# Four cross-attention layers and their feed-forward stages: earlier loads and splits, a feed-forward by tiles, a router beside the base product

### Which function is being tuned?

```python
x = x + tanh(g_xattn[0]) * attn0(layernorm(x), ctx, ...)      # 32 heads, 8 groups, biases
x = x + tanh(g_ffn[0])   * ffn0(layernorm(x), ...)
x = x + tanh(g_xattn[1]) * attn1(layernorm(x), ctx, ctx, ...) # rope, causal
x = x + tanh(g_ffn[1])   * ffn1(layernorm(x), ...)
x = x + tanh(g_xattn[2]) * attn2(layernorm(x), ctx, ...)      # keys: ctx and x, head size 96
x = x + tanh(g_ffn[2])   * ffn2(layernorm(x), ...)
x = x + tanh(g_xattn[3]) * attn3(layernorm(x), ctx, ...)      # rms norm of q and k
x = x + tanh(g_ffn[3])   * ffn3(layernorm(x), ...)

def ffn0(x):
    tern_w = where(abs(weight) < 0.1, 0, sign(weight))
    y = (x @ tern_w.T + bias) * scale
    y = (y - mean(y)) * rsqrt(var(y) + eps) * ln_gamma + ln_beta
    return round(tanh(y / quant_scale) * 127) / 127

def ffn1(x1):   # w_up, w_down: 4-bit codes through a table, times a scale for each 64
    x2 = relu(x1 @ w_up + b_up + x1 @ up_a @ up_b)            # 512 -> 1376
    return x2 @ w_down + b_down + x2 @ down_a @ down_b        # 1376 -> 512

def ffn2(x):    # 8 experts of rank 16, the two best for each token
    probs = softmax(x @ W_router.T)
    w = the two highest probs, divided by their sum, else 0
    h = einsum('nd,erd->ner', x, A) * w[:, :, None]
    return x @ W_base.T + b_base + 2 * einsum('ner,eor->no', h, B)

def ffn3(x):
    return x @ (W_q + (A @ B) / 16).T + bias
```

### Which lines change?

- Start: x is loaded first. The four chunks of the context get a landing place each, so no load waits for a split. ScalarE copies their high parts, GpSimd subtracts one low part and VectorE three, after the first layer norm instead of before it.
- Each feed-forward's loads are issued from the tail of the attention layer ahead of it, as soon as the buffers that they use are free there. The splits of the first weights move to that tail: the ternary weights (stage 0), the first two up and the first down chunk (stage 1), the router's weights (stage 2), and the whole low-rank product with its sum and split (stage 3). Some results go to other buffers.
- The first weights of attention layers 1 to 3 are loaded when the layer or stage that used the buffers is done with them, and are split during the feed-forward (in stage 1 at its end).
- First feed-forward: each tile goes through all steps on its own, with the multiplication by ln_gamma and the sum with ln_beta on GpSimd.
- Second feed-forward: the first chunk's main product precedes the low-rank product.
- Third feed-forward: TensorE computes the base product between the router's product and the experts' transposes; the experts' product is added to the same banks.
- End: each tile of the output is stored on its own.

```diff
...
+        def start_sync_ctx(sp):
             for c in range(DC):
-                if c >= 2:
-                    sp.wait_ge(ctx_lo, c - 1)
-                sp.dma_start(p_sb[:, (c % 2) * 1024:(c % 2 + 1) * 1024],
-                             a["ctxT"][:, c, :]).then_inc(ctx_dma[c % 2], 16)
+                sp.dma_start(ctx_f[c], a["ctxT"][:, c, :]).then_inc(ctx_dma[c], 16)
+            sp.dma_start(ones[:, :], a["c_ones"]).then_inc(const_dma, 16)
...
+            for c in range(1, DC):
                 dve.wait_ge(ctx_hi, c + 1)
-                dve.tensor_tensor(cT_lo[:, c, :], f, cT_hi[:, c, :].bitcast(F32), ALU.subtract).then_inc(ctx_lo, 1)
-            dve.wait_ge(ctx_lo, DC)
+                dve.tensor_tensor(cT_lo[:, c, :], ctx_f[c], cT_hi[:, c, :].bitcast(F32),
+                                  ALU.subtract).then_inc(ctx_lo, 1)
...
+        def start_ctx_high(act, c):
+            act.wait_ge(ctx_dma[c], 16)
+            act.activation(cT_hi[:, c, :], ctx_f[c], ACT.Copy).then_inc(ctx_hi, 1)
+        def start_gpsimd(pool):
+            pool.wait_ge(ctx_hi, 1)
+            pool.tensor_tensor(cT_lo[:, 0, :], ctx_f[0], cT_hi[:, 0, :].bitcast(F32), ALU.subtract).then_inc(ctx_lo0, 1)
...
+                if k == 8:
+                    dve.sem_inc(out_ready, 1)
...
+        def first_high(act, L):
+            if L.i == 2:
+                act.wait_ge(f1_up, H1C)
+            for kind, piece in FIRST_W:
+                if L.i == 2 and kind == "wkv":
+                    act.wait_ge(f1_down, H1C)
+                w_high(act, L, kind, Group(0), piece)
+        def first_low(pool, L):
+            for kind, piece in FIRST_W:
+                w_low(pool, L, kind, Group(0), piece)
...
-            sp.wait_ge(x_ready, 2 * L.i + 1)
-            load_wkv(Group(0))
-            load_wq(Group(0), 0)
-            load_wq(Group(0), 1)
-            load_wq(Group(0), 2)
+            def first():
+                if L.i == 1:
+                    layers[0].wq_lo.wait(sp, 4 * layers[0].n)
+                    layers[0].wkv_lo.wait(sp, 2 * layers[0].n)
+                elif L.i == 2:
+                    sp.wait_ge(f1_lo, H1C)
+                    sp.wait_ge(f1_dlo, H1C)
+                elif L.i == 3:
+                    layers[2].wq_lo.wait(sp, 4 * layers[2].n)
+                    layers[2].wkv_lo.wait(sp, 2 * layers[2].n)
+                load_wq(Group(0), 0)
+                load_wkv(Group(0))
+                if L.i == 0:
+                    start_sync_ctx(sp)
+                load_wq(Group(0), 1)
+            first()
+            if L.i == 0:
+                sp.dma_start(rows[:, :], a["L0_xattn_bo"].partition_broadcast(P)).then_inc(row_dma, 16)
+            if L.i == 1:
+                sp.wait_ge(dq_done, 32)
+            if L.i == 3:
+                sp.wait_ge(x_ready, 7)
             if "vecs" in names:
                 L.vec_dma.inc(sp.dma_start(vecs[:, 0:names["vecs"].shape[1]], names["vecs"]), 16)
             if L.masked:
                 L.vec_dma.inc(sp.dma_start(mask_sb[:, 0:names["mask"].shape[1]], names["mask"]), 16)
+            load_wq(Group(0), 2)
             if L.i == 0:
-                sp.dma_start(rows[:, :], a["L0_xattn_bo"].partition_broadcast(P)).then_inc(row_dma, 16)
+                sp.wait_ge(ctx_lo, DC - 1)
                 dq_sync(sp, None, 0)
-
             if L.pairs:
                 load_wq(Group(0), 3)
...
-            walk(sp, L, lambda: None, head, lambda g: None)
+            walk(sp, L, lambda: None, head, lambda g: (f0_sync, f1_sync, f2_sync, f3_sync)[L.i](sp, L))
...
             def tail(g):
                 weighted_v(g, 3, 1)
+                if L.i == 3:
+                    f3_low_rank(pe)
                 for t in range(NT):
                     use(g, ("end", t), g)
...
             def tail(g):
+                if L.i == 0:
+                    f0_threshold(dve)
+                elif L.i == 1:
+                    f1_up_high(dve, 0)
+                    f1_up_high(dve, 1)
+                    f1_down_high(dve, 0)
+                elif L.i == 2:
+                    f2_router(dve)
                 o_low(g, 3)
+                if L.i == 0:
+                    f0_ternary(dve)
+                elif L.i == 3:
+                    f3_mixed(dve)
 
                 def add(t):
                     use(g, ("end", t), g)
...
-            walk(act, L, prologue, head, lambda g: o_high(g, 3))
+            def tail(g):
+                o_high(g, 3)
+                if L.i == 3:
+                    f3_high(act)
+            walk(act, L, prologue, head, tail)
...
-            walk(pool, L, prologue, head, lambda g: None)
+            def tail(g):
+                if L.i == 1:
+                    f1_up_low(pool, 0)
+                    f1_up_low(pool, 1)
+                    f1_down_low(pool, 0)
+                elif L.i == 3:
+                    f3_low(pool)
+            walk(pool, L, prologue, head, tail)
...
+        def f0_sync(sp, L):
+            L.wo_lo.wait(sp, 4 * L.n)
+            sp.dma_start(wo_f[:, :, :], a["f0_wT"]).then_inc(f0_wdma, 16)
+            L.q_lo.wait(sp, 4 * L.n)
+            sp.dma_start(vecs[:, 0:1], a["L0_ffn_quant_scale"].partition_broadcast(P)).then_inc(f0_dma, 16)
+            L.t_mm.wait(sp, L.group_slots * L.n)
             for i, z in enumerate(("bias", "scale", "ln_gamma", "ln_beta")):
                 sp.dma_start(p_sb[:, i * D:(i + 1) * D], a[f"L0_ffn_{z}"].partition_broadcast(P)).then_inc(f0_dma, 16)
-            sp.dma_start(vecs[:, 0:1], a["L0_ffn_quant_scale"].partition_broadcast(P)).then_inc(f0_dma, 16)
...
+                    pe.matmul(f0_banks[t], hi, f0_hi[c], start=(c == 0), stop=False)
+                    mm = pe.matmul(f0_banks[t], lo, f0_hi[c], start=False, stop=(c == DC - 1))
                 mm.then_inc(f0_mm, 1)
 
+        def f0_threshold(dve):
+            dve.wait_ge(f0_wdma, 16)
+            dve.tensor_scalar(flat(kT_lo[:, :, :]), flat(wo_f[:, :, :]), 0.1, None, ALU.is_ge).then_inc(f0_ge, 1)
+        def f0_ternary(dve):
+            dve.wait_ge(f0_ge, 1)
+            dve.scalar_tensor_tensor(flat(kT_hi[:, :, :]), flat(wo_f[:, :, :]), -0.1,
+                                     flat(kT_lo[:, :, :]).bitcast(F32), ALU.is_le, ALU.subtract,
+                                     reverse1=True).then_inc(f0_w, 1)
         def f0_vector(dve):
...
             y = [wo_f[:, t, :] for t in range(NT)]
+            def normalise(t):
+                dve.wait_ge(f0_pow, t + 1)
+                dve.tensor_scalar(y[t], y[t], ln_mv[:, t, 0:1], ln_rstd[:, t:t + 1],
+                                  ALU.subtract, ALU.mult).then_inc(f0_xn, 1)
             for t in range(NT):
                 dve.wait_ge(f0_mm, t + 1)
-                ins = dve.tensor_tensor(y[t], f0_banks[t], bias, ALU.add)
-            after(dve, ins)
+                after(dve, dve.tensor_tensor(y[t], f0_banks[t], bias, ALU.add))
+                after(dve, dve.tensor_tensor(y[t], y[t], scale, ALU.mult))
+                after(dve, dve.bn_stats(ln_stat[:, t, :], y[t]))
+                after(dve, dve.bn_aggr(ln_mv[:, t, :], ln_stat[:, t, :]))
+                dve.tensor_scalar(ln_var[:, t:t + 1], ln_mv[:, t, 1:2], EPS, None, ALU.add).then_inc(f0_var, 1)
+                if t:
+                    normalise(t - 1)
+            normalise(NT - 1)
+            def add(t):
+                dve.wait_ge(f0_tanh, t + 1)
+                after(dve, dve.tensor_scalar(y[t], y[t], 127.0, ROUND, ALU.mult, ALU.add))
+                after(dve, dve.tensor_scalar(y[t], y[t], -ROUND, 1.0 / 127.0, ALU.add, ALU.mult))
+                after(dve, dve.scalar_tensor_tensor(x_sb[:, t, :], y[t], gates[:, 4:5], x_sb[:, t, :],
+                                                    ALU.mult, ALU.add))
+            finish(dve, 2, add)
+        def f0_gpsimd(pool):
+            pool.wait_ge(f0_dma, 16 * 5)
+            gamma, beta = (p_sb[:, i * D:(i + 1) * D] for i in (2, 3))
+            y = [wo_f[:, t, :] for t in range(NT)]
+            def pow_(t):
+                pool.wait_ge(f0_var, t + 1)
+                pool.tensor_tensor(ln_rstd[:, t:t + 1], ln_var[:, t:t + 1], half[:, 0:1], ALU.pow).then_inc(f0_pow, 1)
...
+                if t + 1 < NT:
+                    pow_(t + 1)
+                pool.wait_ge(f0_xn, t + 1)
+                pool.tensor_tensor(y[t], y[t], gamma, ALU.mult).then_inc(f0_gamma, 1)
+                pool.wait_ge(f0_gamma, t + 1)
+                pool.tensor_tensor(y[t], y[t], beta, ALU.add).then_inc(f0_y, 1)
...
-        def f1_sync(sp):
-            sp.wait_ge(x_ready, 4)
+        def f1_sync(sp, L):
+            L.wq_lo.wait(sp, 4 * L.n)
+            L.wkv_lo.wait(sp, 2 * L.n)
             sp.wait_ge(dq_out, 16 * 32)
             for c in range(H1C):
-                if c == 0:
-                    sp.dma_start(la_f, a["f1_la"]).then_inc(f1_vec, 16)
-                    sp.dma_start(lb_f, a["f1_lb"]).then_inc(f1_vec, 16)
...
-                if c == 0:
+                if c == 1:
```

(197 more changed lines are left out.)

169 lines of the change are left out of this document (60 added, 109 removed).

### What does the profiler show before the change?

How to read it: one execution, slowest core, us unless ns; L and a number is a source line. 1 busy time by engine, 2 the same in 40 slices (tenths; PEclk the granted TensorE clock), 3 DMA queues, 4 the chain that set the end, 5 groups by cost and what they waited for, 6 DMA issues and landing times.

```text
span 2253.6 us, 33253 instructions
## 1 busy us (share of the span) xinstructions
PE 1992.7 (88%) x10874; PEld 1666.5 (74%) x10874; DVE 1463.5 (65%) x2737; ACT 1020.2 (45%) x2256; POOL 900.4 (40%) x955
## 2 busy tenths in 40 slices
PE   4999999999638899998887999996789999999996
PEld 3788888887436777777565888886578888888874
DVE  4777777777567777776433556554467776677774
ACT  1666666666314444443112544442145555455550
POOL 1545555554225555454321323321234444344430
PEclk9999999999868999999888999998799999999998
DMA  3122222121120211110211101001201110111101
GB/s 134 33 82 72 85 70 70 54 73 52 57 70 29 76 47 51 47 47 20 88 36 36 29 11 32 22 1 34 70 10 43 43 44 15 48 43 43 34 1 43
DMA packets 47021, 106.77 MB, mean 47 GB/s; under 512 B 6016, under 2 KB 21888, under 8 KB 43056
## 3 DMA queue, kind: packets, MB, share of 16 engines
q1 hardware_dynamic: 46896, 105.14, 14.9%
HBM read 98.37 MB, written 6.75 MB: 47 GB/s over the span
## 4 chain that ended last, share of the span: by engine, by line
PE 63%; DVE 18%; ACT 8%; issue 7%; DMA 3%; POOL 1%; SPq 1%; ACTq 0%; DVEq 0%; POOLq 0%
PE psX L366 21%; PE psQ L366 12%; PE psS L366 11%; PE psO L366 10%; PE psT L689 5%; DVE pT_lo L841 1%; PE psT L366 1%; DVE dq_space L454 1%; ACT pT_hi L1019 1%; DVE nmax L829 1%; DVE p_sb L823 1%; ACT oT_hi L1041 1%; DVE nbias L827 1%; ACT dq_space L441 1%; DVE nbias L817 1%
## 5 line engine op out<-in xcount | busy, mean ns | idle before, releaser
L1124 POOL TENSOR_SCALAR p_sb<-p_sb,rrec 128x512 f32<-128x512 f32 (+1 forms) x320 | 265.8, 831 | 703.6 <-DVE rrec L837 703.5
L1019 ACT ACTIVATE pT_hi<-psT 128x512 fp32r<-128x512 f32 (+2 forms) x384 | 235.1, 612 | 385.1 <-PE psT L689 385.0
L841 DVE TENSOR_TENSOR pT_lo<-psT,pT_hi 128x512 fp32r<-128x512 f32 (+2 forms) x384 | 271.2, 706 | 82.2 <-ACT pT_hi L1019 82.2
L366 PE MATMUL psO<-pT_hi,v_hi 128*128 128x256 f32 (+1 forms) x832 | 257.0, 309 | 69.9 <-DVE oT_lo L862 33.9
L689 PE MATMUL psT<-ident,p_sb 128*128 128x128 f32 x1600 | 244.3, 278 | 12.4 <-POOL p_sb L1124 9.2
L366 PE MATMUL psO<-pT_lo,v_hi 128*128 128x256 f32 (+1 forms) x832 | 238.6, 287 | 0.0
L366 PE MATMUL psO<-pT_hi,v_lo 128*128 128x256 f32 (+1 forms) x832 | 238.5, 287 | 0.0
L689 PEld LDWEIGHTS psT<-ident,p_sb 128*128 128x128 f32 x1600 | 196.8, 143 | 51.5 <-POOL p_sb L1124 14.0
L366 PEld LDWEIGHTS psO<-pT_hi,v_hi 128*128 128x128 f32 (+1 forms) x832 | 156.4, 188 | 85.2 <-issue 40.3
L366 PE MATMUL psQ<-xnT_hi,wq_hi 128*128 128x512 f32 (+1 forms) x448 | 191.5, 427 | 17.2 <-POOL wq_lo L1131 16.4
L1012 ACT ACTIVATE p_sb<-psS,nbias 128x512 f32<-128x512 f32 (+1 forms) x192 | 145.3, 757 | 126.1 <-DVE nbias L831 126.1
(11 more groups left out here) (325 smaller groups left out, 4753.7 us busy)
## 6 DMA issues: line engine op xcount, KB each, us to landing
wq_f<-in_a_wq SPq DMA_DIRECT2D x96, 256.0 KB, 2.7
wo_f<-in_a_wo SPq DMA_DIRECT2D x24, 1024.0 KB, 5.4
wkv_f<-in_a_wkv SPq DMA_DIRECT2D x24, 512.0 KB, 3.8
mask_sb<-in_codes SPq DMA_DIRECT2D x32, 174.0 KB, 2.5
qscr<-in_amax SPq DMA_DIRECT2D x32, 174.0 KB, 2.3
w<-qscr SPq DMA_DIRECT2D x32, 174.0 KB, 1.9
wo_f<-in_f_wT SPq DMA_DIRECT2D x3, 1024.0 KB, 5.1
wq_f<-in_a_wq SPq DMA_DIRECT2D x16, 192.0 KB, 2.3
```

Of the source, the lines that this page charges most:

```text
L366: mm = pe.matmul(dst, w, m, start=(first and k == 0), stop=(last and k == n - 1))
L841: L.t_lo.inc(dve.tensor_tensor(pT_view(L, pT_lo, j), t_view(L, j), pT_view(L, pT_hi, j).bitcast(F32), ALU.subtract))
L1019: L.t_hi.inc(act.activation(pT_view(L, pT_hi, j), t_view(L, j), ACT.Copy))
L1124: L.s_norm.inc(pool.tensor_scalar(p_view(L, j), p_view(L, j), rrec[:, j:j + 1], 1.0, ALU.mult, ALU.mult))
```

### How long did it take before?

| what | value |
|---|---|
| time, median of 3 runs | 2248.95 us (2247.39 to 2251.37) |
| the profiled execution: its own time | 2255.36 us |
| the profiled execution: its span | 2253.6 us |
| TensorE busy | 1992.7 us (88%) |
| VectorE busy | 1463.5 us (65%) |
| ScalarE busy | 1020.2 us (45%) |
| GpSimd busy | 900.4 us (40%) |
| HBM read, written | 98.37 MB, 6.75 MB |

### Faster or slower?

Faster: a run takes 2.3% less time than it did.

The changed kernel takes 2197.41 us (median of 4 runs, 2194.48 to 2198.53) against 2249.0 us before (median of 4 runs): a ratio of 0.9768 (95% interval 0.9751 to 0.9785), or 51.6 us less, at the interval's ends 48 to 56.

A forecast was written before the change was run, and what follows sets the result against it. Attention is TensorE-bound and unchanged; five stretches between, 315.7 us, are bound by late loads, splits and VectorE. Their gains sum to 75 us, 2249 to 2174, with a little taken off for tails: 2176 us, range 2160 to 2193.

The forecast's parts named there:

- Feed-forward 0: First feed-forward: landing, ternary split and next layer's loads leave the chain, GpSimd sets the pace; 73.5 to 51 us, 22 us.
- The attention tails: Last stage's landing, low-rank product and split move into the attention tail, costing TensorE about 2 us there.
- Feed-forward 1: Second feed-forward: only its entry and exit change, TensorE being busy 95 of 115 us; 11 us gained.
- Start: Start: x lands first, its statistics and transposes run under the context's loads; first projection from 32.4 to about 21.5: 11 us.
- Feed-forward 2: Third feed-forward: 7.44 us landing goes, router's 6 us hides behind base product, VectorE's four additions end it; 14 us.
- Feed-forward 3: Last stage: some 18 us move into attention tail, output by tiles saves 2; 17 us net of the tail's cost.
- The strongest way to the slower side: Weight waits stall attention's last outputs and GpSimd's splits hold up norms; all given back, 2258 us; chance of slower 0.03.

### Why was the prediction right in direction and too large?

Forecast was 2176 us (2160 to 2193); measured 2197.41. The direction and the main cause were right, the size was not: 75 us were summed, 51.6 came.

**The main cause.** The gain comes from loads and splits that left the path between the attention layers, together with the new start. The kernel with the new loads, start and output but the old orders of work took 0.9791 of the time before, some 47 us less, of the changed kernel's 52; of these, the start and the output by tiles are 10 by the traces (32.4 us to 24.5, and 5.5 to 3.3 us from the last addition to the end). Conversely, with the new orders but all loads and splits behind the finished x, the kernel took 2227.59 us and lost some 28 of the 52 us.

**Where the sum was wrong.** One cause stands behind about half of the shortfall of 20 us: the sum took VectorE and GpSimd for independent, and here they were not. VectorE operations that take 0.4 to 0.75 us alone took 1.2 to 1.75 us beside GpSimd's. That is 5.5 us in feed-forward 0, shown by leaving GpSimd's steps out, and by estimates 3.7 us in a tail and 1.9 us at the start.

- *Feed-forward 0, 22 us forecast, 15.5 measured.* The step that failed: that GpSimd's two operations a tile (ln_gamma, ln_beta) would be the pace and overlap VectorE. VectorE was the pace, at 44.9 us busy in 56.9, and GpSimd's operations made its own slower: 1.4 to 1.6 us in place of 0.4 to 0.75. With GpSimd's two steps left out, the stretch took 51.0 us with VectorE's instructions unchanged, and VectorE's busy time fell to 39.4 us. That is the 51 us of the forecast, reached only without the work that the forecast counted on. Another 1.1 us of the miss is the forecast's window: it counted from 73.5 us, and the stretch is 72.4. The overlap was paid for with what it gained: with everything in one sweep on VectorE the stretch took 56.8 us.
- *The attention tails, 2 us forecast.* The work moved there cost about twice 3.7 us in the trace of the changed kernel. In layer 1, which was not in the sum, three copies on VectorE stood ahead of the low part that TensorE waits for: with them behind it the tail was 3.7 us shorter. The copies took 3.86 us beside GpSimd's subtractions, where one takes 0.43 us alone. With them behind, VectorE is idle for 1.7 us at that place anyway. So, as an estimate, three copies at 0.43 us would have fitted in and cost nothing. In layer 3 the low-rank product took 3.62 us where TensorE without it waits 1.46, and the 48 matmuls behind took 12.72 us instead of 11.18, at a clock of 0.87 instead of 1.00. In four other kernels with this product in the tail the two pieces were longer still, 18.0 us three times and 20.5 once against 16.3, so the cost is 3.7 to 7.8 us. The clock was a part that the sum did not have.
- *Feed-forward 1, 11 us forecast, 7.0 measured.* That only the entry and the exit change is the step that failed. They gave 7.4 and 3.0 us, as thought. But both first chunks and the low-rank product now stand ahead of the first chunk's activation, so TensorE waited 2.4 us for ScalarE and VectorE and went on at the lower clock (0.67): from the first product to the start of the third chunk 19.8 us against 16.4. With the old order of the products this part took 16.4 us again and the entry 9.3 us instead of 5.6, so the new order lost in the middle what it gained at the entry.
- *Start, 11 us forecast, 7.9 measured.* The forecast had the first layer norm run under the context's loads and the first projection at 21.5 us; it came at 24.5. The transfers were over by 17.5 us, but three high parts of the context stand in ScalarE's order behind the layer norm's last tile, on which it waited 2.4 us until 19.3; VectorE's low parts came after them, until 24.4 us. That wait goes back to GpSimd: VectorE's normalisation of the last tile ran beside GpSimd's subtraction of the first low part and took 2.48 us, where it takes 0.55: that subtraction stands behind GpSimd's own share of the norm, but not behind VectorE's. By this difference it makes up some 1.9 of the 3.1 us; that is an estimate, which no run separates.
- *Feed-forward 2, 14 us forecast, 13.9 measured.* The mechanism held, down to the four VectorE additions in a row that end it and cost: the first product began 8.0 us sooner after the last addition of the layer, the part from there to the addition on the chain was 9.8 us shorter (25.4 us), and the part behind it 3.9 us longer (12.3 us). The base product beside the router, for which some 6 us were taken, gave 4.1: with the old order the stretch took 46.2 us. That the sum came out so close is in part luck.
- *Feed-forward 3, 20.4 us measured.* The forecast was 17 net of 2 in the tail (its terms, 18 and 2 less 2, make 18). The path to the output product shrank by 15.7 us, not by 18; the output by tiles gave 2.2; and 2.5 us came from the clock, as the product took 10.9 us instead of 13.4. That last term was not in the sum, and it made up for the first.

With the misses, 3.1 + 6.5 + 4.0 in the stretches, 5.1 in layer 1 (of which its tail is 3.7) and 1.1 net in layer 3 and its stage, 75 becomes 55 us. The remaining 3 or 4 us to 51.6 are within what executions of one program differ by: attention 2, with the same TensorE work in all kernels, took between 370.7 and 375.3 us.

**The strongest way to the slower side.** It said that waits for early weights hold up the attention's last outputs and that GpSimd's splits hold up the norms, until all 75 us are given back. Its mechanism was real but small: 3.7 us in the tail of layer 1, and 5.5 us by GpSimd's hold on VectorE in feed-forward 0.

### What carries over to other kernels?

Between two stages, list every load, split and small product that does not need the stage's result, and put it ahead; here that was 28 to 37 of 52 us, as the other half of the change was there or not. But place it behind the last instruction that the critical engine waits for, not ahead of it: three copies in the wrong place cost 3.7 us. In these traces work handed to GpSimd cost VectorE nothing only where VectorE at that time read PSUM or computed statistics; look for the same operation with two durations before counting on the overlap.

### What was not expected of the hardware?

- A VectorE copy, 128x512 float32 in SBUF, took 0.43 us in feed-forward 1 and 1.48 us in attention 1's tail beside GpSimd's splits: more than three times as long, and longer than the GpSimd operation itself (1.26 to 1.3 us). With the copies behind the low part, the first two fell where GpSimd was idle and took 0.75 us together; the third ran beside its next subtraction and took 1.51.
- After the low-rank product, whose operands have 16 rows, the following product's first nine matmuls came 0.43 us apart and the later ones 0.23, though TensorE had no idle time in the 3.62 us ahead of it. The granted clock was 1.00 in the product's own 3.62 us and 0.87 in the 12.72 behind. After 1.46 us of waiting in its place it was 1.00. In the kernel with layer 1's copies behind, the clock fell while the low-rank product still ran (0.88 over its 4.05 us, 0.79 over the 13.90 behind). What it was in the low-rank product that lowered the clock was not separated.
- One attention layer's time moves by 5 to 10 us with the clock though its TensorE work is the same (370.7 to 375.3 us at 0.97 to 0.95, and once 612.3 instead of 602 us at 0.96); effects of a few us had to be read from their stretch.
